# Four chained cross attentions on one core: a reordered head, and half of the block-diagonal keys moved by on-chip transfers

### What does this kernel compute?

```python
x = L0(x, ctx)      # 16 heads of 8 channels over 256 keys, output xn * std + mean, with a key mask
x = L1(ctx, x)      # 8 sequences, 128 queries; keys are ctx and x together (256), 16 heads of 16, mask on the ctx keys, then RMS norm and MLP
x = L2(x, ctx, ctx) # two cross attentions of 16 heads of 128, then layer norm and MLP
x = L3(x, ctx)      # 8 sequences, 128 queries, 128 keys, 16 heads of 16, mask on the keys, then MLP

# L1, the second attention (B=8, P=128 keys of ctx + 128 latents)
kv   = (concat([x, latents], 1) @ kv_w + kv_b).reshape(b, p + k_len, 16, 16, 2)
attn = einsum('bkhd,bnhd->bhkn', q, kv[..., 0]) / 16
attn = softmax(where(full_mask, attn, -inf))
out  = einsum('bhkn,bnhd->bkhd', attn, kv[..., 1])

# L3, the last attention
scores = einsum('bhqd,bhkd->bhqk', q, k) * 0.25
attn   = softmax(where(mask, scores, finfo.min))
```

### What was edited?

In the head, the mask of the first attention is worked out for the first sequence alone, and for the others later; the clearing of two constant tiles moves ahead of the wait for the masks, and the rest of the second layer's mask work moves behind; the inputs of sequences 1 to 7 are loaded in four parts, three of which, with the row vectors, the identity and the weights of the second attention, are issued after key-block transfers; the first values are taken a few events later, and a GpSimd memset waits for the first selection cast. In the second and last attention only the even group of a step goes through selection matmuls and copies; the rows of the odd group are moved by 6 SyncE transfers straight from the projected keys to their places (`key_rows`), with 2 more for the mask rows in the first two steps of an iteration, and the score matmul of the odd group waits for them. Some projections of keys stand at other places in the order.

```diff
@@ -71,7 +71,7 @@
 
 
 ATT = {
-    "L1": dict(iters=4, keys=256, units=2, key_tiles=2, stack_a=3, stack_d=2),
+    "L1": dict(iters=4, keys=256, units=2, key_tiles=2, stack_a=2, stack_d=1),
     "L3": dict(iters=4, keys=128, units=1, key_tiles=1, stack_a=2, stack_d=1),
 }
 STEPS = 4
@@ -177,9 +176,9 @@
     per_it = STEPS * per_step
     total = c["iters"] * per_it
 
-    prep = {"L1": [(0, "pq", 0), (1, "pk", 0), (2, "pk", 1)], "L3": [(0, "pq", 0), (0, "pk", 0)]}[ph]
-    dense = {"L1": [(1 * 4 + 3, "dk", 0), (2 * 4 + 1, "dq", 0), (2 * 4 + 3, "dk", 1), (3 * 4 + 3, "dv", 0), (4 * 4 + 3, "dv", 1)],
-             "L3": [(2 * 2 + 1, "dk", 0), (2 * 2 + 1, "dq", 0), (4 * 2 + 1, "dv", 0)]}[ph]
+    prep = {"L1": [(0, "pq", 0), (1, "pk", 0)], "L3": [(0, "pq", 0), (0, "pk", 0)]}[ph]
+    dense = {"L1": [(1 * 4 + 3, "dk", 0), (2 * 4 + 1, "dq", 0), (3 * 4 + 1, "dk", 1), (3 * 4 + 3, "dv", 0), (4 * 4 + 3, "dv", 1)],
+             "L3": [(1 * 2 + 1, "dk", 0), (2 * 2 + 1, "dq", 0), (4 * 2 + 1, "dv", 0)]}[ph]
     after = {"L1": "L1r", "L3": "L3nm"}[ph]
     more = {}
@@ -582,6 +583,15 @@
                 eng.wait_ge(A[ph]["teA"], i // n + 1)
             else:
                 eng.wait_ge(A[ph]["teD"], i - i // n)
+
+        def dense_keys(ph, part, it, m):
+
+            return dk[part][:, m // 2, :] if ph == "L1" else dk[part][:, m // 2, (it % 2) * D:(it % 2 + 1) * D]
+
+        def rows_moved(eng, ph, s):
+
+            before = 0 if ph == "L1" else 6 * 2 * STEPS + 2 * 4
+            eng.wait_ge(ks_in[s % 2], 16 * (before + 6 * (s // 2 + 1) + 2 * (s // STEPS + 1)))
 
         def taken(eng, name):
@@ -631,6 +644,31 @@
                     sp.dma_start(kbd[s % L0_BLOCKS][r, j, :].bitcast(F32), qk[r, s % L0_STACKS, D:2 * D].bitcast(F32))\
                       .then_inc(kb_in[s % 2], 16)
 
+            def key_rows(ph, s):
+
+                a, c = A[ph], ATT[ph]
+                it, m = divmod(s, STEPS)
+                n = 2 * c["keys"]
+                to = ks[ph][s % 2][:, 2 * n:4 * n]
+                if s < 2:
+                    sp.wait_ge(a["mask"], 1)
+                    sp.wait_ge(g_setup, (2 if ph == "L1" else 4) + s)
+                else:
+                    sp.wait_ge(a["sm"], 2 * c["units"] * (s - 1))
+                blocks = to.rearrange("p (m h n) -> p h m n", m=2, h=2).bitcast(F32)
+                if m < 2:
+                    for j in range(2):
+                        sp.dma_start(blocks[64 * j + 48:64 * j + 49, j, :, 0:P],
+                                     mb13[0:1, 2 * it * P:(2 * it + 2) * P].rearrange("p (m n) -> p m n", m=2).bitcast(F32))\
+                          .then_inc(ks_in[s % 2], 16)
+                sp.wait_ge(a["dense"], dense_at(ph, it, "dk", m // 2 if ph == "L1" else 0))
+                for j in range(2):
+                    r = 32 * ((2 * m + 1) % 4) + 16 * j
+                    for part in range(3):
+                        sp.dma_start(blocks[64 * j + 16 * part:64 * j + 16 * part + 16, j, :, :],
+                                     dense_keys(ph, part // 2, it, m)[r:r + 16, :].rearrange("p (m n) -> p m n", m=2).bitcast(F32))\
+                          .then_inc(ks_in[s % 2], 16)
+
             def pack(n):
                 if n >= 2:
                     sp.wait_ge(w_lo[n % 2], n // 2)
@@ -638,9 +676,9 @@
 
             both_inputs(0, 1, x0_in)
             sp.dma_start(w0.rearrange("p a b -> p (a b)"), packs[STORED_AT["L0w0"]][:, 0:3 * P]).then_inc(l0w_in, 16)
+            sp.dma_start(mt8[:, :, :].rearrange("p b d -> p (b d)"), mask_t[0].partition_broadcast(P)).then_inc(c_in, 16)
             sp.dma_start(col[:, :], cols).then_inc(col_in, 16)
             sp.dma_start(pt[0:1, 2, 0:2 * P], inds).then_inc(c_in, 16)
-            sp.dma_start(mt8[:, :, :].rearrange("p b d -> p (b d)"), mask_t[0].partition_broadcast(P)).then_inc(c_in, 16)
             sp.dma_start(pt[0:1, 3:6, :].bitcast(I32).rearrange("p a b -> p (a b)")[:, 0:B * P], mask_s2).then_inc(c_in, 16)
             for n, name in enumerate(PACKS):
                 if n == PACK_AT["L1sel0"]:
@@ -649,21 +687,34 @@
                             continue
                         if e == "pp":
                             key_blocks(i)
+                            if i == 1:
+                                sp.dma_start(row[:, :, :].rearrange("p r d -> p (r d)"), rows[0].partition_broadcast(P)).then_inc(d_in, 16)
+                                sp.dma_start(ident[:, :], ident_in).then_inc(d_in, 16)
+                                sp.dma_start(mraw3[:, :], mask_s3).then_inc(d_in, 16)
+                            if 1 <= i <= 3:
+                                more_inputs(i)
+                            if i == 4:
+                                pack(PACK_AT["L1att0"])
+                                pack(PACK_AT["L1att1"])
                         elif (e, i) == ("w", "L1att1"):
                             pack(PACK_AT["L1sel0"])
                         elif (e, i, k) == ("nT", "ctx", [2]):
                             pack(PACK_AT["L1sel1"])
-                if not name.startswith("L1sel"):
+                for ph in ATT:
+                    if name == ph + "w2_0":
+                        for s in range(4 * STEPS - 2):
+                            key_rows(ph, s)
+                    if name == ph + "w2_1":
+                        for s in range(4 * STEPS - 2, 4 * STEPS):
+                            key_rows(ph, s)
+                if not name.startswith(("L1att", "L1sel")):
                     pack(n)
                 if name == "L2p1_0":
                     sp.wait_ge(N["L2n1"]["lo"], B // 2)
                     for k in range(2):
                         sp.dma_start(XH[:, 4 * k:4 * k + 4, :].rearrange("p b d -> p (b d)"), packs[STORED_AT[f"L3sel{k}"]]).then_inc(s3_in, 16)
                 if n == 1:
-                    sp.dma_start(row[:, :, :].rearrange("p r d -> p (r d)"), rows[0].partition_broadcast(P)).then_inc(d_in, 16)
-                    sp.dma_start(ident[:, :], ident_in).then_inc(d_in, 16)
-                    sp.dma_start(mraw3[:, :], mask_s3).then_inc(d_in, 16)
-                    both_inputs(1, B, x_in)
+                    more_inputs(0)
                 if name[:3] == "L2p" and name[-1] == "0":
                     i = int(name[3:-2])
                     if i >= 2:
@@ -777,14 +830,14 @@
                                                     start=i == 0, stop=i == 1)
                     j_full(last, (a["stA"], nA * s + 1))
                     return
-                for g in [2 * m + gi] if ph == "L1" else [2 * m, 2 * m + 1]:
-                    n, dst = (512, bank) if ph == "L1" else (D, bank[:, (g % 2) * D:(g % 2 + 1) * D])
-                    for i in range(2):
-                        nc.tensor.matmul(dst, sel[:, 4 * (g % 4) + 2 + i, :], dk[i][:, g // 4, 0:n], start=i == 0, stop=False,
-                                         skip_group_check=True)
-
-                    last = nc.tensor.matmul(dst[:, 0:D], indr[:, :], mb13[:, 2 * it * P:(2 * it + 2) * P],
-                                            start=False, stop=True, skip_group_check=True)
+                g = 2 * m
+                dst = bank[:, 0:2 * ATT[ph]["keys"]]
+                for i in range(2):
+                    nc.tensor.matmul(dst, sel[:, 4 * (g % 4) + 2 + i, :], dense_keys(ph, i, it, m), start=i == 0, stop=False,
+                                     skip_group_check=True)
+
+                last = nc.tensor.matmul(dst.rearrange("p (m n) -> p m n", m=2)[:, :, 0:P], indr[:, :], mb13[:, 2 * it * P:(2 * it + 2) * P],
+                                        start=False, stop=True, skip_group_check=True)
                 j_full(last, (a["stA"], nA * s + 2 + gi), (a["stD"], nD * s + 1 + gi))
 
             def att(ph, e, i, *k):
@@ -813,10 +866,14 @@
                         pe.wait_ge(Z["mx"], L0_UNITS)
                     bank = ps[:, SCORE_BANKS[ph][i % n], :]
                     if ph == "L1":
+                        if r == 1:
+                            rows_moved(pe, ph, s)
                         last = nc.tensor.matmul(bank, qs[:, s % 2, k * D + im * P:k * D + (im + 1) * P],
                                                 ks[ph][s % 2][:, (2 * k + im) * 512:(2 * k + im + 1) * 512], start=True, stop=True)
                     else:
                         for g in range(2):
+                            if r == 0 and g == 1:
+                                rows_moved(pe, ph, s)
                             last = nc.tensor.matmul(bank[:, g * D:(g + 1) * D], qs[:, s % 2, g * D + im * P:g * D + (im + 1) * P],
                                                     ks[ph][s % 2][:, (2 * g + im) * D:(2 * g + im + 1) * D], start=True, stop=True)
                     last.then_inc(a["sm"], 1)
@@ -1164,17 +1223,10 @@
                     else:
                         act.wait_ge(g_setup, 2 + i if ph == "L1" else 4 + i)
                     bank = j_take()
-                    if ph == "L1":
-
```

(84 more changed lines are left out.)

### What did one profiled run look like?

The page is one execution under the profiler, slowest core; times in us unless marked ns, Lnnn a source line. Parts: engine busy times, 40 slices in busy tenths (PEclk is TensorE's granted clock), DMA queues, the critical chain, the costliest instruction groups (busy, mean ns, idle before and its releaser), DMA issues.

```text
span 1197.3 us, 23845 instructions
## 1 busy us (share of the span) xinstructions
PE 1066.7 (89%) x8224; PEld 942.0 (79%) x8224; DVE 745.9 (62%) x1778; ACT 731.6 (61%) x2114; POOL 319.3 (27%) x433
## 2 busy tenths in 40 slices
PE   3899897799978999999998979999999779788788
PEld 3677676677758989999997869999998779666588
DVE  5777685778886645555555645555555576666773
ACT  2577775778875445666665556666665543688852
POOL 5234333765440012211111103111111121243410
PEclk8899999999989999999999999999999989899999
DMA  6111111000001021111001111100111100100000
GB/s 196 25 29 45 41 28 38 2 2 1 19 2 63 19 88 45 46 44 45 24 27 62 45 38 52 43 27 24 42 45 39 51 36 1 36 2 19 19 10 27
DMA packets 20412, 43.32 MB, mean 36 GB/s; under 512 B 3395, under 2 KB 10949, under 8 KB 20294
## 3 DMA queue, kind: packets, MB, share of 16 engines
q1 hardware_dynamic: 20294, 41.80, 10.4%
HBM read 36.54 MB, written 1.05 MB: 31 GB/s over the span
## 4 chain that ended last, share of the span: by engine, by line
PE 67%; DVE 13%; ACT 10%; issue 7%; POOL 1%; DMA 1%; SPq 0%; DVEq 0%; ACTq 0%; POOLq 0%
PE ps L702 14%; PE ps L704 14%; PE ps L703 14%; PE ps L926 4%; PE ps L902 4%; PE ps L1054 3%; ACT pt L1185 2%; PE ps L830 2%; PE ps L911 2%; PE ps L1041 1%; DVE nm L1715 1%; PE ps L1032 1%; PE ps L853 1%; PE ps L783 1%; DVE nmax L1523 1%
## 5 line engine op out<-in xcount | busy, mean ns | idle before, releaser
L1766 POOL TENSOR_TENSOR pt<-pt,prec 128x256 f32<-128x256 f32 (+1 forms) x224 | 180.9, 808 | 640.6 <-DVE prec L1592 501.5
L1240 ACT ACTIVATE pt<-ps,nmax 128x129 f32<-128x129 f32 x256 | 92.1, 366 | 100.7 <-DVE nmax L1584 99.9
L702 PE MATMUL ps<-rs 128*128 128x256 f32 x480 | 143.7, 299 | 4.4 <-DVE rs L1606 3.4
L1381 DVE TENSOR_TENSOR rs<-wraw,rs 128x256 fp32r<-128x256 f32 (+2 forms) x116 | 68.1, 589 | 123.4 <-ACT rs L1109 122.9
L704 PE MATMUL ps<-rs 128*128 128x256 f32 x480 | 136.8, 285 | 0.0
L703 PE MATMUL ps<-rs 128*128 128x256 f32 x480 | 136.7, 285 | 0.0
L1185 ACT ACTIVATE pt<-ps,nmax 128x256 f32<-128x256 f32 (+1 forms) x256 | 105.0, 422 | 43.2 <-DVE nmax L1523 35.2
L702 PE MATMUL ps<-ht,rs 128*128 128x256 f32 (+1 forms) x304 | 107.4, 353 | 9.4 <-DVE X L1545 2.7
L703 PE MATMUL ps<-ht,rs 128*128 128x256 f32 (+1 forms) x304 | 100.9, 332 | 0.0
L704 PE MATMUL ps<-ht,rs 128*128 128x256 f32 (+1 forms) x304 | 100.8, 332 | 0.0
L702 PEld LDWEIGHTS ps<-rs 128*128 128x128 f32 x480 | 92.6, 193 | 7.6 <-DVE rs L1606 5.3
(11 more groups left out here) (203 smaller groups left out, 3055.1 us busy)
## 6 DMA issues: line engine op xcount, KB each, us to landing
wraw<-in_packs SPq DMA_DIRECT2D x52, 512.0 KB, 3.4
rs<-rs SPq DMA_DIRECT2D x128, 32.0 KB, 1.8
bvr<-in_l2rows SPq DMA_DIRECT2D x16, 256.0 KB, 4.5
row<-in_rows SPq DMA_DIRECT2D x2, 640.0 KB, 4.7
XH<-in_packs SPq DMA_DIRECT2D x2, 512.0 KB, 3.8
out<-X SPq DMA_DIRECT2D x4, 256.0 KB, 2.1
X<-in_x SPq DMA_DIRECT2D x1, 896.0 KB, 8.6
XH<-in_ctx SPq DMA_DIRECT2D x1, 896.0 KB, 10.8
```

Of the source, the lines that this page charges most:

```text
L702: nc.tensor.matmul(dst, w[0], m[1], start=start, stop=False)
L1240: last = nc.scalar.activation(prob[:, g % 3, k * D:k * D + P + 1], ps[:, S_BANK + g % 2, k * D:k * D + P + 1], ACT.Exp, bias=nmax[:, g % 4 ...
L1381: last = nc.vector.tensor_tensor(dst[1], src, f32(dst[0]), ALU.subtract)
L1766: nc.gpsimd.tensor_tensor(pr, pr, prec[:, u % 4, 0:nh].unsqueeze(2).broadcast_to([P, nh, keys]), ALU.mult)\
```

### How long did it take before?

| what | us |
|---|---|
| time, median of 3 runs (lowest to highest) | 1200.11 (1197.36 to 1200.18) |
| the profiled execution: its own time, and its span in the trace | 1199.05, 1197.3 |
| busy over the span: PE, VectorE, ScalarE, GpSimd | 1066.7, 745.9, 731.6, 319.3 |
| mask row of all 8 sequences on one partition, head (L1645) | 2.64 |
| key-block transfer of 32 KB, issue to landing, median of 128 (L631) | 1.8 |
| inputs X and ctx of sequences 1 to 7, 896 KB each, issue to landing | 8.6, 10.8 |
| copy of the lower half of a key bank on VectorE: second attention (L1514, x28 of 200 to 330 us), last attention (L1519, x32) | 0.695, 0.424 |
| mask matmul of a key stack on PE, second attention (L786) | 0.280 |
| idle time of PE before the score matmuls of the last attention (L820), ended by the key copies on ScalarE (L1176) and VectorE (L1519) | 4.2, 4.0 |

### What did the forecast say?

Late first scores bound the head, ScalarE the last attention; in the second, PE was busy 112.78 and ScalarE 99.70 of 130 us. Sum: 1200.1 - 4 (head) - 8 (second) - 6 (last) = 1182 us, range 1173 to 1194.

### Faster or slower?

Faster: a run takes 1.1% less time than it did.

| | median us | runs | ratio to the kernel before (95% interval) |
|---|---|---|---|
| before, beside it | 1201.61 | 9 | |
| changed | 1189.80 | 9 | 0.9893 (0.9873 to 0.9912) |
| changed, timed once more in another set, before at 1201.66 | 1189.07 | 5 | 0.9892 (0.9865 to 0.9919) |

The change makes the kernel 1.1% faster: 1201.66 x (1 - 0.9892) = 13.0 us. The forecast of 1182 us was a gain of 18; the measured time lies in its range.

The account below looks back on a forecast made before the run.

Parts of the forecast that it names:

- PE and ScalarE shrink alike in the second attention, so 8 us come through: Second attention, 16 steps: losing one of two key stacks shrinks PE, ScalarE and VectorE by about 9 us; 8 kept.
- ScalarE bounds the last attention and gives up 6.0 us: Last attention: ScalarE, busy 91.89 of 110 us, bounds it and loses 16 copies of 372 ns, 6.0 us; 6 kept.
- The head keeps 4 of 5.8 us: Head: first scores come 5.8 us earlier, but VectorE gets some 3.5 us of mask work after them; 4 us kept.
- 2.3 us of the lead come from the short mask, 3.5 from the loads: Head: first mask cut to an eighth saves about 2.3 us; inputs issued behind the first key blocks save about 3.5.
- The transfers mostly hide: Both changed attentions: 6 to 8 sync-queue transfers, 5.4 to 6.6 us a step, mostly hide behind steps of 8 and 6.
- The way to a slower kernel: Both changed attentions: transfers outlast a step, scores wait 1 us in each of 32 steps, about 1214 us; slower 0.06.

### Why was the prediction right, and where its sizes were off?

The forecast was 1182 us, a gain of 18: 4 in the head, 8 in the second attention, 6 in the last. Measured: 1189.8 us, 1.1% less (interval 0.9 to 1.3%), about 13 us. Direction and mechanism held; by the medians every term was too large, by 1.3 to 1.6 us, so no error made up for another. The intervals of the parts run alone (0.2 to 4.6, 4.6 to 8.7 and 2.5 to 6.9 us) still hold the forecast 4, 8 and 6; what was mis-sized is read from the traces.

The main cause of the gain is that the second and last attention lose one of two stacks of key selections per step, matmuls and copies both. With the second attention's keys alone moved the kernel took 6.6 us less, with the last attention's alone 4.7 us less, with the head alone 2.4 us less.

- "PE and ScalarE shrink alike in the second attention, so 8 us come through": nearly. The stretch from its first scores to the third layer shrank by 6.9 us. PE's busy time in it fell by 7.6 us, 0.47 a step where 0.6 had been estimated, ScalarE's by 7.4 instead of 9.3. With the matmuls run again, unread, 3.0 us came back; with ScalarE's copies repeated 3.7 us; with VectorE's repeated none. The stretch felt both PE and ScalarE, and it took the relief of both to get the whole.
- "ScalarE bounds the last attention and gives up 6.0 us": this step failed, in its size and in its limit. Two copies in a row overlap, so half of the copies were worth 4.3 us of ScalarE's busy time (10.1 before, 5.8 after), not 16 x 372 ns. And ScalarE, though the busiest there (83.5 of 95.8 us), was not what held the stretch: with its copies repeated, and 82.6 us busy, it took 92.3 us against 92.0 in the changed kernel. The matmuls run again cost 1.8 us. The stretch shrank by 4.2 us, mean of three traces with the old stretch (96.2) against three with the new (92.0). Of those, 1.3 to 2.4 us are not explained by putting back any one engine's work; the key projections that now stand earlier in the order were not tried by themselves.
- "The head keeps 4 of 5.8 us": it keeps 2 to 3. The first scores started 5.0 us earlier, close to the estimate, but 3 to 4 us of that were gone at the first PV matmul (the first product of the attention with the values), because VectorE, which got the rest of the masks (1.9 us, not the 3.5 of the forecast) and the first values (0.8 us) behind the first scores, then holds up the score matmuls (3.2 us of waits for the maxima instead of 0.5). With the squares of six sequences left out on VectorE, the first PV came 3.1 us earlier. The mean end of the first attention is 203.0 us in seven traces with the new head and the new or old keys, 204.7 in three with the old head: 1.7 us. Part of that difference is the clock's. Where the first PV matmuls ran at a granted clock of 1.00, the first attention's last PV started at 201.1 and 201.5 us with the new head, 203.8 and 204.1 with the old; where they ran at 0.53 to 0.67, at 203.0 to 204.2 and 206.2. At a like clock the head keeps about 2.6 us.
- "2.3 us of the lead come from the short mask, 3.5 from the loads": about right with both parts in place, 1.6 and 3.4 us: the fourth key block is issued at 14.56 us instead of 16.12 and lands in about 1.9 us instead of 5.32. But the mask's part hangs on the loads. With the loads issued early again and the short mask kept, the first scores started at 21.0 us, against 21.5 before and 16.5 changed: the mask alone is worth 0.5 us, as the key blocks then wait behind the inputs.
- "The transfers mostly hide": right. Without any of them the time was 1187.7 us against 1189.8, not told apart by the intervals; SyncE waited 61.5 us for PE in the second attention and 14.9 in the last, so the transfers were ahead. One issue took about 0.6 us and a landing 1.9 in the median, as forecast. In the last attention there was little to spare: in one of two traces of the changed kernel a landing took 3.05 us and PE waited 0.2 us for it. The way to a slower kernel, scores that wait a microsecond a step for them, did not come.

The clock took little of the 5 us between forecast and result. Each run's mean granted clock is on record, and at a like clock the gain is 13.5 to 14.3 us: 1191.5 against 1205.0 us in the runs at 0.963 to 0.966 (5 of the changed kernel, 4 of the one before), 1185.7 against 1200.0 at 0.972 to 0.974 (4 and 17). That is about one us more than the 13 us of the ratio. What stays open is the unexplained part of the last attention's gain, and whether ScalarE's repeated copies cost 3.7 us in the second attention by their time or because a PSUM bank came free later.

### What carries over to other kernels?

A stretch can feel the work of several engines, and the busiest by share need not be one of them: in the second attention ScalarE's copies counted and VectorE's did not, though VectorE was busier (170 against 156 of 233 us). So put each engine's work back alone and see which the stretch still feels. A copy's mean time multiplied by a count overstates what an engine gives up where copies overlap; take the group's busy time. A lead won at the start lasts only if the engine that comes next has room; here the work moved behind the first results of the head went to an engine that was full just then. Moving rows by many small on-chip transfers cost nothing that could be told from the spread here, where buffers came free ahead of their use and the issuing queue was seen waiting for the consumer.

### What did the runs show of the hardware?

A sum of squares on VectorE (128x256, both inputs in SBUF) took 0.424 us in the best case and 1.37 us at 24.80 us in the changed kernel, while a GpSimd subtraction ran from 23.43 to 25.89 us:

```profile
23.43 2.46 POOL L1873 TENSOR_TENSOR rs<-fs,rs 128x512 fp32r<-128x512 f32 x1
...
24.80 1.37 DVE L1497 CUSTOM_DVE_ANT_0 fs<-fs 128x256 f32<-128x256 f32 x1
```

It ends at 26.17, about 0.3 us after the GpSimd one, and the GpSimd one is longer too (1.28 us in the median of its seven). The same sum took 1.37 and 1.36 us beside the same subtraction with the head alone changed and with VectorE's copies repeated. The Trainium skill, page "SBUF — State Buffer", section "Who interferes with whom", says that a VectorE instruction with two SBUF inputs contends with a GpSimd instruction that reads SBUF. The trace agrees for the sum of squares, whose two inputs are in SBUF; which of the two waited for the other, and when, it does not show.

The same 32 PV matmuls took 1.93 us at a granted clock of 1.00 (2.4 GHz throughout) in the kernel before and 3.16 us at 0.60 (mostly at 1.2 GHz) in the changed one, from 45.13 and 43.91 us: the whole lead of 1.2 us that was left there, so that both traces stand at 47.0 us again. In the trace of the head alone the same place was passed at a clock of 1.00 in 1.93 us, and the lead of 2.7 us lasted to the second attention. Of the ten traces in which the statistics and the loads stand as in one of the two kernels, four had 1.00 there and six 0.53 to 0.67 (2.82 to 3.61 us), with the old head and with the new. PE had been waiting 2.57 us for VectorE just ahead of it in the changed kernel and 1.96 us in the kernel before; why the clock fell in one and not in the other is not settled.
